# ScalarE's order in the first feed-forward stage of a two-layer attention kernel

## The chip, the cores and the metric

The kernel runs on one core of a Trainium2 chip. The metric is the device time of one execution in microseconds (us); a kernel is judged by the median of its runs. A profiled execution gives the trace from which the rows below are taken.

## The reference, cut to what matters

`x` has 64 batches of 128 tokens with 128 features, `ctx` 64 batches of 77 tokens with 128 features. Two layers, each an attention to `ctx` and a feed-forward, each on a normalised `x` and added to it:

```
x = x + xattn0(layernorm(x), ctx)
x = x + ffn0(layernorm(x))           # the stage that the change touches
x = x + xattn1(layernorm(x), ctx)
x = x + moe1(layernorm(x))           # 8 experts, the two best of each token

def ffn0(x):                         # D = 128, FF = 512
    h = gelu(x @ ternary(W1).T + b1, approximate=False)
    return h @ ternary(W2).T + b2
```

## The kernel before, in words

The kernel has four stages that follow each other, each a block in which every engine has its own hand-written list of instructions, ordered by semaphores: the first attention, the first feed-forward, the second attention with the routing of tokens to experts, and the experts. `x` stays in SBUF (`X`) all the time.

The feed-forward (`feed_forward0`, L813 to L1091) works on 16 groups of 4 batches (512 tokens). For one group g:

- VectorE takes mean and variance (`stats_of`, L932), GpSimd the reciprocal standard deviation (`norm`, L890), VectorE the offset (`offset_of`, L939).
- ScalarE normalises batch by batch, four activations (`normalise`, L1000, its instruction at L1006).
- TensorE transposes the four tiles into `psX` (`transpose_x`, L1045, L1050).
- VectorE cuts off the low bits of the transposed group (`cut`, L966) and subtracts, which gives the low part `xl` (L971); ScalarE copies the cut values as the high part `xh` (`keep_high`, L1009, L1013).
- TensorE multiplies the ternary weights W1 with high and low part, for four chunks c of 128 hidden features (`up`, L1053, L1059 and L1060), into `psU[c]`.
- ScalarE applies GELU with the bias b1 to each chunk (`gelu`, L1015, L1019), into `hT`.
- TensorE multiplies with W2, batch by batch over the four chunks (`down`, L1062, L1068); it waits before the first batch for all four GELUs of the group.
- GpSimd has added b2 to `X` (`add_b2`, L898); VectorE adds the product to `X` (L993).

The groups overlap. TensorE's step g does, for k = 0 to 3, `up` of group g + 1 chunk k and `down` of group g batch k, with the transposes of group g + 2 behind k = 0:

```
for k in range(FC):
    if has(g, 1):
        up(g + 1, 1 - p, k)
    down(g, p, k)
    if k == 0 and has(g, 2):
        transpose_x(g + 2)
```

ScalarE's step g (L1029) does the GELUs of group g + 1, the high part of group g + 2 and the normalisation of group g + 3, in the order GELU 0, GELU 1, normalise 0 and 1, GELU 2, high part, normalise 2, GELU 3, normalise 3. `over_groups` (L863) writes steps 0 to 4 and 11 to 15 out and runs steps 5 to 10 in a hardware loop of two steps each. Ahead of step 0 each engine has a start of its own; ScalarE's normalises groups 0 and 1, keeps the high part of group 0, does the four GELUs of group 0, keeps the high part of group 1 and normalises group 2.

ScalarE's functions come from tables. The load instruction is not written in the kernel; the compiler puts it ahead of the activation that needs it. In the block of the feed-forward it stands at present before the first GELU (L1019). The stage before ends with exponentials and plain copies on ScalarE. While a stage begins, SyncE also starts loading the experts' weights (`W`, L881) and the first contexts of the next attention (L883), for later stages.

The routing stage behind it issues 128 indirect scatters from GpSimd (L1350). The expert stage (L1784 on) is matrix products on TensorE again.

Of the kernel before, what the change touches and what calls it, by code (L numbers as in the profile page):

```python
# [17 lines left out]
ACT = mybir.ActivationFunctionType  # L18
# [40 lines left out]
def later(n, least):  # L59

    return type(n) is not int or n >= least
# [19 lines left out]
def build(nc, x, ctxT, pack, weights, before, tokens, padding, out, phases="ABCD"):  # L81
    with ExitStack() as stack:
# [25 lines left out]
        if "B" in phases:  # L108
            W = sb("W", [128, E, WCOLS])
            next_mv = [sb(f"c_mv{p}", [128, GB, 2]) for p in range(2)]  # L110
            offset1 = sb("c_offset1", [128, B])
            rstd1 = sb("c_rstd", [128, B])
            ctx = sb("c_ctx", [128, 2, GB, KEYS])
            ctx_in = [sem(f"c_ctx_in{p}") for p in range(2)]
            feed_forward0(nc, sem, X, xg, P, halves, epsilons, passed, weights, W, W1r, next_mv, offset1, rstd1, ctx, ctx_in, ctxT)
# [697 lines left out]
def feed_forward0(nc, sem, X, xg, P, halves, epsilons, passed, weights, W, W1r, next_mv, offset1, rstd1, ctx, ctx_in, ctxT):  # L813
# [4 lines left out]
    with ExitStack() as stack:  # L818
        def sb(name, shape, dt=F32):
            return stack.enter_context(nc.sbuf_tensor(name, shape, dt))  # L820
# [8 lines left out]
        offset = [sb(f"b_offset{p}", [128, GB]) for p in range(2)]  # L829
        next_stats = sb("b_next_stats", [128, GB, 6])  # L830
        next_veps = sb("b_next_veps", [128, GB])
        xn = sb("b_xn", [128, GB, D])
        cut = sb("b_cut", [128, GB * S])
        xh = [sb(f"b_xh{p}", [128, GB * S], F32R) for p in range(2)]
# [19 lines left out]
        down_done = sem("b_down_done")  # L854
        x_done = sem("b_x_done")
        offset_done = sem("b_offset_done")
        next_stats_done = sem("b_next_stats_done")
        next_aggr_done = sem("b_next_aggr_done")
        next_veps_done = sem("b_next_veps_done")
# [3 lines left out]
        def over_groups(eng, step):  # L863

            for g in range(5):
                step(g, g % 2)
            with eng.Fori(2, (G - 6) // 2) as h:
                step(2 * h + 1, 1)
                step(2 * h + 2, 0)
            for g in range(G - 5, G):  # L870
                step(g, g % 2)

        def has(g, ahead):

            return type(g) is not int or g + ahead < G

        with nc.Block() as block:
            @block.sync
            def _(sp):
                for e in range(E):  # L880
                    sp.dma_start(W[:, e], weights[e]).then_inc(weights_in, 16)  # L881
                for p in range(2):
                    sp.dma_start(ctx[:, p], ctxT[:, p * GB:(p + 1) * GB, :]).then_inc(ctx_in[p], 16)  # L883
                sp.wait_ge(weights_in, 16 * E)
                for p in range(2):
                    sp.wait_ge(ctx_in[p], 16)
# [111 lines left out]
            @block.scalar  # L998
            def _(act):
                def normalise(g, p, some):  # L1000
                    if some[0] == 0:
                        act.wait_ge(offset_done, g + 1)
                        if later(g, 1):
                            act.wait_ge(xT_done, g)
                    for b in some:
                        nc.scalar.activation(xn[:, b, :], xg(g, b), ACT.Identity, bias=offset[p][:, b:b + 1],  # L1006
                                             scale=rstd[p][:, b:b + 1]).then_inc(xn_done, 1)

                def keep_high(g, p):  # L1009
                    act.wait_ge(cut_done, g + 1)  # L1010
                    if later(g, 2):
                        act.wait_ge(up_done, FC * (g - 1))
                    nc.scalar.copy(xh[p][:], cut[:]).then_inc(xh_done, 1)  # L1013

                def gelu(g, p, c):  # L1015
                    act.wait_ge(up_done, FC * g + c + 1)
                    if later(g, 2) and c == 0:
                        act.wait_ge(down_done, g - 1)
                    nc.scalar.activation(hT[p][:, c, :], psU[c][:], ACT.Gelu, bias=P("b1")[:, c:c + 1]).then_inc(gelu_done, 1)  # L1019

                normalise(0, 0, range(GB))
                keep_high(0, 0)
                normalise(1, 1, range(GB))
                for c in range(FC):
                    gelu(0, 0, c)
                keep_high(1, 1)
                normalise(2, 0, range(GB))

                def step(g, p):  # L1029
                    for c in range(FC):  # L1030
                        if has(g, 1):
                            gelu(g + 1, 1 - p, c)
                        if c == 1 and has(g, 3):
                            normalise(g + 3, 1 - p, (0, 1))
                        if c == 2 and has(g, 2):
                            keep_high(g + 2, p)
                        if c >= 2 and has(g, 3):
                            normalise(g + 3, 1 - p, (c,))
                over_groups(act, step)

            @block.tensor
            def _(pe):
# [1042 lines left out]
```

## Time and profile before

| what | value |
|---|---|
| median of 3 runs | 1012.37 us (1011.15 to 1013.97) |
| the profiled execution, its own time | 1013.01 us |
| its span, first to last instruction | 1011.2 us |
| mean granted TensorE clock | 0.931 of full speed |
| busy: TensorE, VectorE, ScalarE, GpSimd | 876.7, 626.3, 609.8, 667.5 us |
| the feed-forward stage | 389.7 to 501.7 us of the span |

In the rows below, PE is TensorE, PEld its weight loads, DVE VectorE, ACT ScalarE, POOL GpSimd; L1068 is line 1068 of the kernel; `b_` tiles belong to the feed-forward. In a timeline the first number is the start of an instruction in us from the start of the span, the second how long it lasted (of a merged run of equal ones: from the first's start to the last's end), and the bracket tells the idle time of the engine just before it and what ended it. Matmuls are pipelined, so the distance between two starts tells more than a duration.

### The profile page before, as it was taken

Reading aid. Unit: us, or ns where it says so; the run is one execution under the profiler, and the core shown is the slowest. Engines: PE = TensorE matmul, PEld = TensorE weight load, DVE = VectorE, ACT = ScalarE, POOL = GpSimd, SP = SyncE. Lnnn points to the kernel's source line nnn. Section 1 sums busy time; section 2 is a strip of 40 time slices with the busy share of each in tenths; the row PEclk is TensorE's granted clock in tenths of the full one; section 3 lists DMA queues with packets and bytes.
Section 4 is the critical chain, followed back from the end, with each engine's and each line's share of the span. In section 5 each row is a group of like instructions: output and inputs, shape, how many; then the busy total and the mean of one; then the engine's idle time right before and its main releaser. Section 6 shows DMA issues by size and latency. Waiting matters only on the chain. (4 is left out here: it accounts for less than half of the span.)

```text
span 1011.2 us, 23780 instructions
## 1 busy us (share of the span) xinstructions
PE 876.7 (87%) x6119; PEld 786.4 (78%) x6119; DVE 626.3 (62%) x2044; ACT 609.8 (60%) x1292; POOL 667.5 (66%) x598
## 2 busy tenths in 40 slices
PE   5799999999999996999978777754699999999992
PEld 2798888988888984888866566643599999999992
DVE  3678887888888884677557666655145444444441
ACT  2656666667666664777487777751365555555560
POOL 4746666667576545455317777777388888888875
PEclk9879999999999999999998778766699999999996
DMA  7445556556554525000022222222155555555543
GB/s 204 131 126 138 145 151 153 154 154 155 137 154 133 153 57 201 1 1 1 25 68 86 85 81 78 81 79 88 45 72 68 70 73 71 70 69 72 72 61 28
DMA packets 125484, 95.89 MB, mean 95 GB/s; under 512 B 31777, under 2 KB 117794, under 8 KB 125282
## 3 DMA queue, kind: packets, MB, share of 16 engines
q1 hardware_dynamic: 100354, 76.78, 28.5%
q0 software_dynamic: 24960, 18.11, 13.3%
q10 hardware_dynamic: 128, 0.53, 0.2%
q8 instruction: 16, 0.26, 0.1%
q14 instruction: 26, 0.21, 0.1%
HBM read 56.95 MB, written 40.69 MB: 97 GB/s over the span
## 5 line engine op out<-in xcount | busy, mean ns | idle before, releaser
L1876 POOL DMA_INDIRECT out<-d_y,d_numbers x144 | 226.2, 1571 | 60.6 <-issue 38.2
L733 PEld LDWEIGHTS a_psO<-a_vx,a_probsT 128*128 128x128 f32 x1280 | 158.7, 197 | 29.0 <-POOL a_vx L387 14.5
L733 PE MATMUL a_psO<-a_vx,a_probsT 128*128 128x72 f32 x1280 | 166.0, 279 | 15.4 <-POOL a_vx L387 15.0
L374 POOL TENSOR_TENSOR a_kbd<-a_kfour,par 128x1232 fp32r<-128x1232 f32 x64 | 143.2, 2269 | 54.5 <-DMA a_kfour<-k_parts 51.1
L1942 ACT ACTIVATE d_hT<-d_psU,d_w 128x256 f32<-128x256 f32 x288 | 130.5, 474 | 66.7 <-PE d_psU L1982 62.4
L1991 PEld LDWEIGHTS d_psY<-d_w,d_hT 128*128 128x128 f32 x1152 | 151.0, 192 | 7.3
L1350 POOL DMA_INDIRECT rows<-c_drow,c_slot x128 | 124.0, 968 | 42.6 <-issue 38.5
L1991 PE MATMUL d_psY<-d_w,d_hT 128*128 128x128 f32 x1152 | 151.6, 275 | 0.0
L1982 PE MATMUL d_psU<-d_xT,d_w 128*128 128x256 f32 x576 | 149.9, 384 | 0.9 <-ACT d_xT L1936 0.9
L472 DVE TENSOR_REDUCE a_most<-a_psS 128x8 f32<-128x616 f32 x128 | 101.2, 791 | 36.4 <-PE a_psS L708 36.1
L611 ACT ACTIVATE a_probs<-a_shifted 128x616 f32<-128x616 f32 x128 | 91.4, 714 | 49.8 <-DVE a_shifted L476 49.6
L1982 PEld LDWEIGHTS d_psU<-d_xT,d_w 128*128 128x128 f32 x576 | 99.6, 193 | 9.5 <-ACT d_xT L1936 1.7
L476 DVE TENSOR_TENSOR a_shifted<-a_psS,a_most 128x616 f32<-128x616 f32 x128 | 102.4, 800 | 6.5
L619 ACT COPY a_probsT<-a_psT 128x640 f32<-128x640 f32 x128 | 88.0, 687 | 26.0 <-PE a_psT L718 24.5
L1906 DVE TENSOR_TENSOR d_yb<-d_psY,d_w 128x256 f32<-128x256 f32 x72 | 30.6, 425 | 112.2 <-PE d_psY L1991 112.2
L718 PE MATMUL a_psT<-par,a_probs 128*128 128x128 f32 x640 | 93.9, 278 | 0.1
L1898 DVE COPY d_w<-W 128x1156 f32 x72 | 57.3, 796 | 41.3 <-issue 41.2
L718 PEld LDWEIGHTS a_psT<-par,a_probs 128*128 128x128 f32 x640 | 80.1, 144 | 0.9 <-issue 0.3
L708 PE MATMUL a_psS<-a_kbd,a_qfour 128*128 128x308 f32 x256 | 72.2, 365 | 8.6 <-DMA a_qfour<-q_parts 3.7
L1068 PEld LDWEIGHTS b_psY<-par,b_hT 128*128 128x128 f32 x512 | 66.4, 193 | 10.3 <-ACT b_hT L1019 6.1
L387 POOL TENSOR_TENSOR a_vx<-a_vrows,par 128x216 f32<-128x216 f32 x80 | 42.8, 569 | 44.7 <-DMA a_vrows<-v_parts 44.7
L1068 PE MATMUL b_psY<-par,b_hT 128*128 128x128 f32 x512 | 69.0, 279 | 1.0 <-ACT b_hT L1019 0.2
(213 smaller groups left out, 1504.5 us busy)
## 6 DMA issues: line engine op xcount, KB each, us to landing
a_qfour<-q_parts SPq DMA_DIRECT2D x128, 128.0 KB, 2.9
a_kfour<-k_parts SPq DMA_DIRECT2D x64, 154.0 KB, 3.3
d_xt<-rows SPq DMA_DIRECT2D x72, 130.0 KB, 2.3
W<-weights SPq DMA_DIRECT2D x8, 578.0 KB, 7.0
X<-x_in SPq DMA_DIRECT2D x16, 256.0 KB, 3.0
q_parts<-a_qh SPq DMA_DIRECT2D x16, 256.0 KB, 3.4
q_parts<-a_ql SPq DMA_DIRECT2D x16, 256.0 KB, 2.4
out<-X SPq DMA_DIRECT2D x16, 256.0 KB
```

The source lines that it names most:

```text
L374: nc.gpsimd.tensor_tensor(kbd[p][:, b].rearrange("p j (h k) -> p j h k", k=KEYS), k4[:, :, b * KEYS:(b + 1) * KEYS].unsqueeze(2).to_broadc ...
L472: nc.vector.tensor_reduce(most[u % 2][:], scores, AX_X, ALU.max).then_inc(max_done, 1)
L476: nc.vector.tensor_tensor(shifted[u % 2][:].rearrange("p (a h k) -> p a h k", a=2, k=KEYS), scores, most[u % 2][:].rearrange("p (a h) -> p ...
L611: nc.scalar.activation(probs[u % 2][:, 0:HH * KEYS], shifted[u % 2][:], ACT.Exp, scale=SCALE).then_inc(exp_done, 1)
L718: last = nc.tensor.transpose(psT[:, c * 128:(c + 1) * 128], probs[u % 2][:, c * 128:(c + 1) * 128], P("ident"))
L733: last = mm(psO[:, half * 128:half * 128 + VALUES], probsT[u % 2][:, c * 128:(c + 1) * 128], vx[p][:, c, 2 * b + half, 0:VALUES], start=c ...
L1068: last = mm(psY[p][:, b * D:(b + 1) * D], hT[p][:, c, b * S:(b + 1) * S], P("W2T")[:, c * D:(c + 1) * D], start=c == 0, stop=c == FC - 1)
L1350: nc.gpsimd.indirect_dma_start(rows, bass.IndirectOffsetOnAxis(ap=slot[p][:, j, b:b + 1], axis=0), drow[p][j][:, b, :], None).then_inc(sen ...
L1876: nc.gpsimd.indirect_dma_start(out, bass.IndirectOffsetOnAxis(ap=numbers[k][:, j:j + 1].bitcast(U32), axis=0), y[k][:, j, :], None, comput ...
L1942: nc.scalar.activation(hT[k % 2][:, c, :], psU[c][:, 0:TT], ACT.Gelu, bias=w[k][:, 2 * FF + c:2 * FF + c + 1]).then_inc(gelu_done, 1)
L1982: mm(psU[c][:, 0:TT], w[(k + ahead) % 4][:, c * 128:(c + 1) * 128], xT[(k + ahead) % 2][:], start=True, stop=True).then_inc(up_done, 1)
L1991: done = mm(psY[k % 2][:, j * D:(j + 1) * D], hT[k % 2][:, c, j * 128:(j + 1) * 128], w[k][:, FF + c * D:FF + (c + 1) * D], start=c == 0, ...
```

## The change

In the feed-forward, on ScalarE alone: a GELU of one column (bias column 0 of `b1` into a new tile `first_gelu`) is put ahead of the first normalisation, so that the first activation of the stage is a GELU; the high part of group 1 is copied between the second and the third GELU of group 0, not behind the fourth; and in every step normalise 2 goes from before GELU 3 to behind it. ScalarE waits at the end for the event of the small GELU.

```
--- before.py
+++ after.py
@@ -829,6 +829,7 @@
         offset = [sb(f"b_offset{p}", [128, GB]) for p in range(2)]
         next_stats = sb("b_next_stats", [128, GB, 6])
         next_veps = sb("b_next_veps", [128, GB])
+        first_gelu = sb("b_first_gelu", [128, 1])
         xn = sb("b_xn", [128, GB, D])
         cut = sb("b_cut", [128, GB * S])
         xh = [sb(f"b_xh{p}", [128, GB * S], F32R) for p in range(2)]
@@ -854,6 +855,7 @@
         down_done = sem("b_down_done")
         x_done = sem("b_x_done")
         offset_done = sem("b_offset_done")
+        table_loaded = sem("b_table_loaded")
         next_stats_done = sem("b_next_stats_done")
         next_aggr_done = sem("b_next_aggr_done")
         next_veps_done = sem("b_next_veps_done")
@@ -1018,12 +1020,14 @@
                         act.wait_ge(down_done, g - 1)
                     nc.scalar.activation(hT[p][:, c, :], psU[c][:], ACT.Gelu, bias=P("b1")[:, c:c + 1]).then_inc(gelu_done, 1)
 
+                nc.scalar.activation(first_gelu[:], P("b1")[:, 0:1], ACT.Gelu).then_inc(table_loaded, 1)
                 normalise(0, 0, range(GB))
                 keep_high(0, 0)
                 normalise(1, 1, range(GB))
                 for c in range(FC):
                     gelu(0, 0, c)
-                keep_high(1, 1)
+                    if c == 1:
+                        keep_high(1, 1)
                 normalise(2, 0, range(GB))
 
                 def step(g, p):
@@ -1034,9 +1038,10 @@
                             normalise(g + 3, 1 - p, (0, 1))
                         if c == 2 and has(g, 2):
                             keep_high(g + 2, p)
-                        if c >= 2 and has(g, 3):
-                            normalise(g + 3, 1 - p, (c,))
+                        if c == 3 and has(g, 3):
+                            normalise(g + 3, 1 - p, (2, 3))
                 over_groups(act, step)
+                act.wait_ge(table_loaded, 1)
 
             @block.tensor
             def _(pe):
```

## Rows read from the trace of the kernel before

**Rows 1.** Busy time by stage: us, PE, PEld, DVE, ACT, POOL (x instructions), PEclk, DMA share, GB/s
```profile
389.70:501.70 112.00, 103.24 (x717) 91.46 (x717) 71.66 (x325) 75.21 (x145) 57.25 (x78) 0.98 0.12 46
...
715.70:968.00 252.30, 250.94 (x1711) 234.96 (x1712) 117.42 (x324) 145.81 (x332) 200.77 (x131) 0.98 0.53 69
```

**Rows 2.** Who waited for whom, 389 to 500 us: total us, times, longest
```profile
PEld b_psY L1068 <- ACT b_hT L1019: 6.1, 12, 0.6
```

**Rows 3.** Timeline of ScalarE, 392 to 404 us: start, us, engine, line, operation [idle before]
```profile
392.74 1.65 ACT L1006 ACTIVATE b_xn<-X,b_offset,b_rstd 128x128 f32<-128x128 f32 x4 [6.58 <-DVE b_offset L943]
...
396.69 1.65 ACT L1006 ACTIVATE b_xn<-X,b_offset,b_rstd 128x128 f32<-128x128 f32 x4 [0.20 <-DVE b_offset L943]
398.36 1.28 ACT L1019 ACT_TABLE_LOAD   x1
399.65 2.42 ACT L1019 ACTIVATE b_hT<-b_psU,par 128x512 f32<-128x512 f32 x4
401.94 0.63 ACT L1013 CAST b_xh<-b_cut 128x512 fp32r<-128x512 f32 x1
402.45 1.66 ACT L1006 ACTIVATE b_xn<-X,b_offset,b_rstd 128x128 f32<-128x128 f32 x4
```

**Rows 4.** Timelines of VectorE and TensorE, 399 to 412 us
```profile
399.26 0.69 DVE L966 TENSOR_SCALAR b_cut<-b_psX 128x512 uint32<-128x512 uint32 x1 [1.31 <-PE b_psX L1050]
399.99 0.69 DVE L971 TENSOR_TENSOR b_xl<-b_psX,b_cut 128x512 fp32r<-128x512 f32 x1
...
402.63 0.50 PE L1059 MATMUL b_psU<-b_xh,W1r 128*128 128x512 f32 x1 [3.40 <-ACT b_xh L1013]
...
404.31 1.06 PE L1050 MATMUL b_psX<-par,b_xn 128*128 128x128 f32 x4
...
410.15 0.48 PE L1059 MATMUL b_psU<-b_xh,W1r 128*128 128x512 f32 x1
...
410.69 1.05 PE L1068 MATMUL b_psY<-par,b_hT 128*128 128x128 f32 x8
411.58 0.61 PE L1050 MATMUL b_psX<-par,b_xn 128*128 128x128 f32 x4
```

**Rows 5.** Timelines of TensorE and its weight loads, 430 to 443 us
```profile
430.00 0.60 PE L1050 MATMUL b_psX<-par,b_xn 128*128 128x128 f32 x4
...
433.39 0.39 PE L1060 MATMUL b_psU<-b_xl,W1r 128*128 128x512 f32 x1
...
434.42 0.48 PE L1059 MATMUL b_psU<-b_xh,W1r 128*128 128x512 f32 x1
...
435.15 0.97 PEld L1068 LDWEIGHTS b_psY<-par,b_hT 128*128 128x128 f32 x8 [0.45 <-ACT b_hT L1019]
...
436.14 0.60 PE L1050 MATMUL b_psX<-par,b_xn 128*128 128x128 f32 x4
...
441.66 0.97 PEld L1068 LDWEIGHTS b_psY<-par,b_hT 128*128 128x128 f32 x8 [0.58 <-ACT b_hT L1019]
...
442.65 0.60 PE L1050 MATMUL b_psX<-par,b_xn 128*128 128x128 f32 x4
```

**Rows 6.** Timeline of ScalarE, 434 to 435.5 us
```profile
434.03 0.49 ACT L1006 ACTIVATE b_xn<-X,b_offset,b_rstd 128x128 f32<-128x128 f32 x1
434.43 0.67 ACT L1019 ACTIVATE b_hT<-b_psU,par 128x512 f32<-128x512 f32 x1
434.99 0.48 ACT L1006 ACTIVATE b_xn<-X,b_offset,b_rstd 128x128 f32<-128x128 f32 x1
```

**Rows 7.** Busy time and granted clock (PEclk) of three short stretches, columns as above
```profile
389.70:394.40 4.70, 2.29 (x9) 1.61 (x9) 2.58 (x17) 1.65 (x4) 1.45 (x4) 1.00 0.78 271
...
404.30:407.40 3.10, 3.10 (x15) 2.91 (x14) 1.96 (x7) 1.53 (x4) 1.17 (x1) 0.52 0.00 0
...
715.70:724.60 8.90, 7.79 (x18) 5.09 (x18) 2.27 (x3) 3.68 (x7) 2.90 (x4) 0.50 0.31 75
```

**Rows 8.** One line's instructions: GpSimd's scatters of the routing stage
```profile
L1350 POOL DMA_INDIRECT rows<-c_drow,c_slot x128: 954/958/1192, 530.7 to 711.5; - x128
```

More of the change, by code:

```diff
@@ L831, in feed_forward0 @@
         next_veps = sb("b_next_veps", [128, GB])
+        first_gelu = sb("b_first_gelu", [128, 1])
         xn = sb("b_xn", [128, GB, D])
@@ L856, in feed_forward0 @@
         offset_done = sem("b_offset_done")
+        table_loaded = sem("b_table_loaded")
         next_stats_done = sem("b_next_stats_done")
@@ L1019, in gelu @@
                     nc.scalar.activation(hT[p][:, c, :], psU[c][:], ACT.Gelu, bias=P("b1")[:, c:c + 1]).then_inc(gelu_done, 1)
+                nc.scalar.activation(first_gelu[:], P("b1")[:, 0:1], ACT.Gelu).then_inc(table_loaded, 1)
                 normalise(0, 0, range(GB))
@@ L1025, in _ @@
                     gelu(0, 0, c)
-                keep_high(1, 1)
+                    if c == 1:
+                        keep_high(1, 1)
                 normalise(2, 0, range(GB))
@@ L1036, in step @@
                             keep_high(g + 2, p)
-                        if c >= 2 and has(g, 3):
-                            normalise(g + 3, 1 - p, (c,))
+                        if c == 3 and has(g, 3):
+                            normalise(g + 3, 1 - p, (2, 3))
                 over_groups(act, step)
+                act.wait_ge(table_loaded, 1)
             @block.tensor
```

## Prediction

> **What bounds the kernel now.** I read the windows by stage first. The feed-forward, the only stage that the change touches, lasts from 389.7 to 501.7 us, and TensorE is busy for 103.2 of its 112.0 us, ScalarE for 75.2 [rows 1]. So TensorE is the bound there, and only what shortens one of its gaps can pay. Next the waits: the one that repeats is the weight load of the down product on the GELU, 12 times, 6.1 us in total [rows 2]. That sum tells how often and where, not what it costs, since a part of each weight load would have run ahead anyway. Then the timelines: of the start on ScalarE [rows 3], of the start on TensorE and VectorE [rows 4], and of two steady steps on both engines [rows 5, 6]. They show three losses, and the change has a part for each.
>
> Names used: G0 to G3 are the four GELUs of a step, K the copy of the high part, N2 and N3 the third and fourth normalisation, T(g) the start of group g's transposes.
>
> **Part 1, the table load at the start.** Behind the second group's normalisation, which ends at 396.69 + 1.65 = 398.34, ScalarE loads the table at 398.36, and G0 begins at 399.65 [rows 3]: 1.29 us on the path, since TensorE has already finished group 0's projection and then idles 3.40 us up to 402.63 [rows 4]. The new one-column GELU goes ahead of the first normalisation. There ScalarE idles 6.58 us up to 392.74 [rows 3]; the other engines begin this stage at about 389.7, so some 3.0 us of cover stand against 1.28 for the load and at most 0.48 (a whole 128-column normalisation [rows 6]) for the activation. I cost them at nothing; if the cover were gone, they would cost up to 1.8 us once. A second load would be needed only if the normalisations dropped the GELU table. They don't now: they alternate with 64 GELUs, and no load stands among them. The wait added at the end comes due long after its event, and nothing is queued behind it.
>
> A page is worth weighing here. Between the load's start and G0 lie 1.29 us, and 0.02 between the normalisation's end and the load [rows 3]. The Trainium skill, "ScalarE: Activation LUTs", section What ACT_TABLE_LOAD costs, puts a drain of about 1380 ns on top of the load, 2.66 us in all. By that the path would shed 2.66, and the sum would be 1.4 us larger; the row shows no drain, so I don't add it.
>
> **Part 2, the second high part between G1 and G2.** The copy stands behind G3 now, at 401.94, and TensorE's next projection starts right behind it at 402.63. I walk the new order with the old durations. Four GELUs in 2.42 us, one of about 0.67, are 0.58 apart. G0 398.36, G1 398.94. K waits for the cut, which VectorE finishes at 399.26 + 0.69 = 399.95 [rows 4], so K starts at 399.99, with about 0.5 us of ScalarE idle before it. K to the next instruction is 0.51 (401.94 to 402.45 [rows 3]): G2 400.50, G3 401.08, its end 401.76. The four normalisations of group 2 start at 401.66 and end 1.66 later, at 403.32. K ends at 400.6 and the low part at 399.99 + 0.69 = 400.68 [rows 4], so TensorE's projection goes at about 400.72 instead of 402.63. T(2) came 0.20 behind its normalisations (402.45 + 1.66 = 404.11 against 404.31 [rows 3, 4]) and now comes at 403.52: **0.8 us** gained. The table alone, with K left behind G3, would give 1.3 for T(2); moving K gives about 0.5 of it back, because G2 and what follows queue behind its wait, and buys TensorE an idle stretch of 1.5 us in place of 3.4. Bounds of this term: 0.5 to 1.3.
>
> **The clock behind that idle.** From 404.3 to 407.4 the granted clock is 0.52, the lower of its two levels (1.2 and 2.4 GHz) [rows 7], after the 3.40 us of idle. T(2) to T(3) takes 411.58 - 404.31 = 7.27 us [rows 4]. A step without a stall takes 5.86 (next part), so the low clock costs 1.4. In the new order TensorE idles 1.5 us, works, and idles twice more for under 1 us each. Earlier in the stage it idled 2.4 us within a stretch granted 1.00 throughout [rows 7], and no fall followed. I take it that the clock holds: **1.4 us**; bounds 0 and 1.4, nearest to the row at 1.00. The Trainium skill, "TensorE: Matmul & The Clock Gate", Part 1, says that the chip judges activity on a beat of its own, so that the same kernel can meet different phases. By that the fall could come again, and the sum would lack this term; it is a rival below.
>
> **Part 3, nothing between K and G3.** In a steady step (T at 430.00) N2 starts at 434.03 and G3 at 434.43: G3 comes 0.40 us late by it [rows 6]. The down product needs all four GELUs, and its weight load waits 0.45 up to 435.15 [rows 5]. What the stall costs I read from a step that has none: from the projection to the down product 410.15 to 410.69 is 0.54, from there to T 0.89 [rows 4]; with the stall 434.42 to 435.15 is 0.73 and to T 0.99 [rows 5]. So 0.19 + 0.10 = 0.29 of the step's 6.14. With G3 at 434.03 it ends at 434.70, just where the weight load's idle starts (435.15 - 0.45), so all but some 0.01 goes: a step of 5.86. G3 could not start sooner than the projection of chunk 3, which ends at 433.39 + 0.39 = 433.78 [rows 5]; there is 0.25 to spare. N2 takes G3's place, and N3 keeps its own: it ended at 434.99 + 0.48 = 435.47, or T + 5.47, against transposes due at T + 5.86. N2 and N3 have no other hurry: GpSimd's add of b2 needs N3, which doesn't move.
>
> There are twelve such steps, 1 to 12, which are also the 12 waits of [rows 2]. Six are written out (6.14 each, gain 0.28). Six are in the hardware loop, with a longer period (436.14 to 442.65 is 6.51) and a longer wait, 0.58 [rows 5]; that is over 0.40, so they can give all of N2's slot, less a remnant: 0.39. What is late next there is K, for which the projection waits; that stays. 6 x 0.28 + 6 x 0.39 = **4.0 us**; bounds 12 x 0.28 = 3.4 and 12 x 0.40 = 4.8.
>
> **The sum.** 0.8 + 1.4 + 4.0 = 6.2 us, by bounds 3.9 to 7.5. Nothing behind the stage should take it back. The routing stage runs at the pace of GpSimd's 128 scatters, from 530.7 to 711.5 us [rows 8], and keeps that whatever TensorE does; the expert stage is TensorE's (250.9 of 252.3 us [rows 1]); both only start sooner. The profiled execution took 1013.01 us (span 1011.2 and 1.8 around it), so it would take 1006.8. It lies 0.6 over the median of the three runs, 1012.37, and against that median I forecast **1006.2 us**.
>
> **The rivals.**
> (a) *The clock falls again.* TensorE still idles 2.5 of about 4.3 us there. Then the middle term goes: 4.8 gained, 1007.6. For: a fall can't be tied to one idle length by these rows. Chance 0.15.
> (b) *The transposes take the wait over.* If two normalisations in a row behind G3 end 0.4 us or more later than I think, or VectorE's offset does, the down product's stall moves to the transposes, and only the start pays: 2.2 gained, 1010.2. Against: N3 keeps its slot and has 0.39 in hand. Chance 0.10.
> (c) *The expert stage meets the clock sooner.* Its first 8.9 us, 715.7 to 724.6, are granted 0.50 [rows 7]. If the earlier start meets the rise up to 6 us sooner in the work, half of that, 3 us, is gained on top: 1003.2. Chance 0.04.
> (d) *Slower: it meets the rise later.* Each microsecond more at the lower level costs half of one in this bound stage. It decides from (6.2 + 3.0) / 0.5 = 18 us on; with 20 us, 10 us are lost: 1016.2. Only a low stretch more than twice that of rows 7 would do it. Chance 0.03.
> (e) *The early GELU doesn't keep the table*, and the load stays where it is: parts 1 and 2 then give nothing, part 3 its 4.0: 1008.4. Chance 0.03; with it, or by some other wait that I have not seen, the whole change comes to nothing in another 0.02.
>
> **How the numbers follow.** The forecast has 0.63. A measurement of this kernel can tell about 0.3%, or 3.0 us, from no change; that bound lies at 1009.3. Faster: the forecast, (a), (c) and (e), 0.85. Same: (b) and the last 0.02, 0.12. Slower: (d), 0.03. The forecast's own bounds run from 1004.9 to 1008.5; the runs scatter from 1011.15 to 1013.97, so I add 1 on each side. The range 1003.8 to 1009.5 then holds the forecast, (a) and (e), about 0.8.
>
> **What would show it.** Right: the table load near 390 us and G0 at 398.4; K between G1 and G2 near 400.0; TensorE's idle before its second projection 1.5 us; T(2) near 403.5, T(3) near 409.4, with the clock at 1.00 between; T to T 5.86 in written-out steps and about 6.1 and 5.9 in the loop; the wait of the down product's weight load on the GELU down from 6.1 us to under 1.5; the stage over 6.2 us sooner. Wrong: a new wait of the transposes on the normalisation, a granted clock near 0.5 anywhere in the stage, a second table load before 501 us, or a later stage that has grown by what this one lost.

## The result and the profile after

| | before | after |
|---|---|---|
| median of 6 runs | 1009.96 us (1005.81 to 1013.97) | 1003.07 us (1001.77 to 1004.28) |
| ratio, after to before | | 0.9933, 95% interval 0.9906 to 0.9960 |
| profiled execution, its span | 1013.01, 1011.2 us | 1002.51, 1000.7 us |
| first attention stage | 389.7 us | 384.6 us |
| feed-forward stage | 112.0 us | 106.8 us |
| routing stage up to the experts' first transposes | 217.3 us | 217.2 us |
| the rest | 292.2 us | 292.1 us |

The change is faster by 0.67%, 6.8 us of 1010 by the ratio, where 6.2 us were forecast. The time itself, 1003.07 us, lies 0.7 below the low end of the forecast's range, 1003.8. Not all that the two profiles differ by need come from the change: of the 10.5 us between the two spans, 5.2 lie in the changed stage and 5.1 in the stage ahead of it, whose code is the same.

Busy time by stage of the kernel after, and one short stretch (columns as in [rows 1]):

```profile
384.60:491.40 106.80, 100.76 (x717) 91.38 (x718) 71.84 (x325) 75.18 (x146) 57.23 (x78) 0.98 0.13 49
491.40:708.60 217.20, 150.10 (x884) 119.59 (x884) 125.80 (x776) 135.59 (x385) 147.68 (x166) 0.79 0.27 80
708.60:1000.70 292.10, 271.67 (x1872) 255.35 (x1872) 127.21 (x358) 158.48 (x361) 226.64 (x145) 0.96 0.50 65
390.10:393.50 3.40, 3.32 (x9) 2.15 (x8) 2.56 (x11) 2.56 (x6) 1.91 (x4) 0.50 1.03 423
```

The first three lines answer to [rows 1]: TensorE's busy share of the feed-forward rose from 103.2 of 112.0 to 100.8 of 106.8 us. The last is a clock fall that [rows 7] had elsewhere: 0.50 from 390.1 to 393.5, 5.5 us into the stage, on group 0's projection. In the profile of before it began 14 us in, just ahead of T(2), and lay on T(2) to T(3). Such a stretch at the lower clock is called a fall below. A clock near 0.5 anywhere in the stage was one of the forecast's signs of being wrong.

ScalarE at the start of the kernel after, for [rows 3]:

```profile
384.57 1.28 ACT L1023 ACT_TABLE_LOAD   x1 [3.54 <-PEq L248]
385.87 0.20 ACT L1023 ACTIVATE b_first_gelu<-par 128x1 f32<-128x1 f32 x1
387.62 1.65 ACT L1008 ACTIVATE b_xn<-X,b_offset,b_rstd 128x128 f32<-128x128 f32 x4 [1.55 <-DVE b_offset L945]
390.74 0.62 ACT L1015 CAST b_xh<-b_cut 128x512 fp32r<-128x512 f32 x1 [1.47 <-DVE b_cut L968]
391.56 1.65 ACT L1008 ACTIVATE b_xn<-X,b_offset,b_rstd 128x128 f32<-128x128 f32 x4 [0.21 <-DVE b_offset L945]
393.12 1.24 ACT L1021 ACTIVATE b_hT<-b_psU,par 128x512 f32<-128x512 f32 x2
395.75 0.62 ACT L1015 CAST b_xh<-b_cut 128x512 fp32r<-128x512 f32 x1 [1.39 <-DVE b_cut L968]
396.28 1.26 ACT L1021 ACTIVATE b_hT<-b_psU,par 128x512 f32<-128x512 f32 x2
397.43 1.64 ACT L1008 ACTIVATE b_xn<-X,b_offset,b_rstd 128x128 f32<-128x128 f32 x4
```

The load of ScalarE's table stands at 384.57, 1.30 us ahead of the one-column GELU, and then ScalarE still idles 1.55 us for the offset: the cover held. The drain that the Trainium skill, "ScalarE: Activation LUTs", section What ACT_TABLE_LOAD costs, adds to a load shows here as little as before: load to activation is 1.30 us, where the page would have 2.66. G0 follows the normalisations of group 1 without a gap (they end at 391.56 + 1.65 = 393.21 and G0 starts at 393.12; activations in a row overlap a little in these rows). K waits 1.39 for the cut, between G1 and G2, where the forecast's walk had about 0.5. In an execution of the same kernel without the fall (`after_third`, below) it waited as long as the walk said:

```profile
395.80 0.62 ACT L1015 CAST b_xh<-b_cut 128x512 fp32r<-128x512 f32 x1 [0.52 <-DVE b_cut L968]
```

TensorE at the start, for [rows 4]:

```profile
389.32 0.66 PE L1055 MATMUL b_psX<-par,b_xn 128*128 128x128 f32 x4 [2.42 <-ACT b_xn L1008]
...
391.57 0.77 PE L1064 MATMUL b_psU<-b_xh,W1r 128*128 128x512 f32 x1
...
394.39 0.60 PE L1055 MATMUL b_psX<-par,b_xn 128*128 128x128 f32 x4
396.55 0.48 PE L1064 MATMUL b_psU<-b_xh,W1r 128*128 128x512 f32 x1 [1.56 <-ACT b_xh L1015]
...
397.59 1.16 PE L1073 MATMUL b_psY<-par,b_hT 128*128 128x128 f32 x8 [0.34 <-ACT b_hT L1021]
399.12 0.66 PE L1055 MATMUL b_psX<-par,b_xn 128*128 128x128 f32 x4 [0.37 <-ACT b_xn L1008]
...
405.05 0.60 PE L1055 MATMUL b_psX<-par,b_xn 128*128 128x128 f32 x4
```

The idle ahead of the second projection is 1.56 us instead of 3.40, and 0.34 and 0.37 us follow; the forecast had 1.5 and twice under 1. T(1) came late, 5.07 us behind T(0), since the fall was on the projection between them.

A steady step, TensorE and then ScalarE, for [rows 5, 6], and the waits of the weight loads, for [rows 2]:

```profile
422.68 0.60 PE L1055 MATMUL b_psX<-par,b_xn 128*128 128x128 f32 x4
...
427.12 0.48 PE L1064 MATMUL b_psU<-b_xh,W1r 128*128 128x512 f32 x1
...
427.67 1.05 PE L1073 MATMUL b_psY<-par,b_hT 128*128 128x128 f32 x8
428.56 0.60 PE L1055 MATMUL b_psX<-par,b_xn 128*128 128x128 f32 x4
```

```profile
426.19 0.61 ACT L1015 CAST b_xh<-b_cut 128x512 fp32r<-128x512 f32 x1
426.70 0.68 ACT L1021 ACTIVATE b_hT<-b_psU,par 128x512 f32<-128x512 f32 x1
427.28 0.87 ACT L1008 ACTIVATE b_xn<-X,b_offset,b_rstd 128x128 f32<-128x128 f32 x2
```

```profile
PEld b_psX L1055 <- ACT b_xn L1008: 3.4, 2, 2.8
...
PEld b_psY L1073 <- ACT b_hT L1021: 1.4, 4, 0.8
```

T to T is 5.88 (422.68 to 428.56), the down product follows its projection by 0.55, and the transposes follow it by 0.89. G3 at 426.70 starts right behind K. The wait on the GELU fell from 6.1 us in 12 places to 1.4 in 4. The wait of the transposes on the normalisation, 3.4 us in 2 places, belongs to T(0), which had 2.8 of it before too, and to T(2), 0.56, which is new; the steps have none.

### The profile page after: what moved, and what is told of

It is laid out like the page before. It is cut to its first block and busy times, and to the rows that moved or that the text cites. A ratio compares the mean times of both kernels' runs of the same rounds, so it can differ in the third digit from the quotient of the medians.

```text
span 1000.7 us, 23782 instructions
## 1 busy us (share of the span) xinstructions
PE 870.4 (87%) x6119; PEld 782.6 (78%) x6119; DVE 625.6 (63%) x2044; ACT 609.6 (61%) x1293; POOL 667.6 (67%) x598
## 5 line engine op out<-in xcount | busy, mean ns | idle before, releaser
L733 PEld LDWEIGHTS a_psO<-a_vx,a_probsT 128*128 128x128 f32 x1280 | 156.3, 194 | 28.5 <-POOL a_vx L387 13.2
L733 PE MATMUL a_psO<-a_vx,a_probsT 128*128 128x72 f32 x1280 | 163.5, 276 | 14.2 <-POOL a_vx L387 13.2
L1911 DVE TENSOR_TENSOR d_yb<-d_psY,d_w 128x256 f32<-128x256 f32 x72 | 30.6, 425 | 112.0 <-PE d_psY L1996 112.0
L1941 ACT COPY d_xT<-d_psX 128x256 f32<-128x256 f32 x72 | 26.8, 372 | 68.6 <-PE d_psX L1978 68.6
```

The source lines that it names most:

```text
L733: last = mm(psO[:, half * 128:half * 128 + VALUES], probsT[u % 2][:, c * 128:(c + 1) * 128], vx[p][:, c, 2 * b + half, 0:VALUES], start=c ...
```

## The experiments

**The three parts alone and in pairs.** The edits are those of the change. All times by stage, "T(2) into the stage" among them, are read from the one profile of each kernel; the ratios are of whole runs, against the kernel before.

`order_only`, the third part alone:

```diff
-                        if c >= 2 and has(g, 3):
-                            normalise(g + 3, 1 - p, (c,))
+                        if c == 3 and has(g, 3):
+                            normalise(g + 3, 1 - p, (2, 3))
```

> Kernel before, with normalise 2 moved behind GELU 3 in every step and nothing else. My theory (three separate parts): the twelve periods T(3) to T(15), 75.1 us before and 71.2 after, fall to 71.2 here too; T(0) to T(3) stays at the start's own 15.7 to 17.1; the kernel is 3.8 us faster. Rival 'the start sets the pace': without the early table load the steps stay at 6.14 to 6.5. On the first attention stage (389.7 us before, 384.6 after, same code): if it is chance, this kernel has some value between or around them; if the change's new tile causes it, this kernel, which has no new tile, shows 389 to 390.

Measured: T(3) to T(15) 71.1 us; feed-forward 106.5; first attention stage 383.7. Ratio 0.9959 (0.9931 to 0.9986). The steps need nothing of the start. T(2) comes 14.5 us into the stage, with the fall on the first projection. And this kernel, which has no new tile, has a first stage shorter than that of the kernel after.

`table_only`, the first part alone:

```diff
...
+                nc.scalar.activation(first_gelu[:], P("b1")[:, 0:1], ACT.Gelu).then_inc(table_loaded, 1)
                 normalise(0, 0, range(GB))
...
```

> Kernel before, with the one-column GELU first and nothing else. My theory: the four GELUs start 1.3 us after less (at T(1) minus 0.3), T(1) to T(2) 5.68 falls to about 4.4, unless the clock falls inside it; the periods T(3) to T(15) stay at 75.1; 1.3 us faster, 2.7 if the clock fall behind T(2) goes too. Rival 'the load is hidden anyway' (the GELU waits for something else that comes as late): T(1) to T(2) stays 5.7. First attention stage: by chance anywhere; if the new tile causes the shorter stage, 384 to 385 here.

Measured: T(1) to T(2) 3.87 us, feed-forward 110.1, T(3) to T(15) 75.1, ratio 0.9988 (0.9965 to 1.0011). The load was on the path, by the start's times; the ratio alone does not tell 1.2 us from nothing. T(1) to T(2) came out under the expected 4.4 because a clock fall delayed T(1); counted from the stage's start, T(2) came at 13.6 us, where before had 14.6: 1.0 gained in spite of the fall. The ratio bears on the first stage too. That stage took 382.9 us in the profile, 6.8 under the first profile of before. If this belonged to the kernel, its runs would be 8.7 us faster, with the feed-forward's 1.9; the ratio's interval ends at 3.5.

`high_only`, the second part alone:

```diff
                 for c in range(FC):
                     gelu(0, 0, c)
-                keep_high(1, 1)
+                    if c == 1:
+                        keep_high(1, 1)
```

> Kernel before, with the second high part between GELU 1 and 2 of group 0 and nothing else. My theory: the table load still holds the GELUs back, so K finds the cut done and waits for nothing; TensorE's second projection starts 1.1 us sooner behind T(1), and T(1) to T(2) stays at 5.7, since the normalisations behind the GELUs end at the same time; same total, or 1.4 us faster if TensorE's shorter idle (2.3 us for 3.4) keeps the clock. Rival 'the early high part is what shortened the start': T(1) to T(2) under 5.2.

Measured: T(1) to T(2) 4.73 us, which is what the rival wanted. But here the distance misleads:

```profile
397.36 1.28 ACT L1019 ACT_TABLE_LOAD   x1
398.65 1.27 ACT L1019 ACTIVATE b_hT<-b_psU,par 128x512 f32<-128x512 f32 x2
399.88 0.62 ACT L1013 CAST b_xh<-b_cut 128x512 fp32r<-128x512 f32 x1
400.41 1.26 ACT L1019 ACTIVATE b_hT<-b_psU,par 128x512 f32<-128x512 f32 x2
401.56 1.64 ACT L1006 ACTIVATE b_xn<-X,b_offset,b_rstd 128x128 f32<-128x128 f32 x4
```

The load is still there, K waits for nothing, and the normalisations behind the GELUs still end late. T(2) comes 14.6 us into the stage (403.25 - 388.7), as in the kernel before (14.6 and 14.7 in its first two profiles). T(1) was late by a clock fall on the first projection; ScalarE's chain, which sets T(2) here, hardly sees that (`order_only` and `before_third`, both with the late copy and the same fall, have T(2) at 14.5). So no gain up to T(2), as my theory had it, and from here on T(2) is counted from the stage's start. Ratio 0.9997 (0.9968 to 1.0025).

`table_order`, the kernel after with the second high part put back:

```diff
                 for c in range(FC):
                     gelu(0, 0, c)
-                    if c == 1:
-                        keep_high(1, 1)
+                keep_high(1, 1)
```

> Kernel after, with the second high part put back behind GELU 3. My theory: K no longer stalls ScalarE, so T(1) to T(2) is 4.1 to 4.4 instead of 4.73, but TensorE idles 2.0 us instead of 1.56 ahead of its second projection; as fast as the kernel after, or 0.5 us faster; 5.1 to 6.2 us faster than before. Rival 'the early high part keeps the clock': the granted clock falls to 0.5 behind T(2), T(2) to T(3) is over 7 us, and the kernel is 1 us slower than the kernel after.

Measured: feed-forward 105.3 us, 0.7 less than the kernel after has when its clock holds (106.0, below). ScalarE and TensorE:

```profile
391.50 2.39 ACT L1021 ACTIVATE b_hT<-b_psU,par 128x512 f32<-128x512 f32 x4
393.78 0.61 ACT L1015 CAST b_xh<-b_cut 128x512 fp32r<-128x512 f32 x1
394.29 1.66 ACT L1008 ACTIVATE b_xn<-X,b_offset,b_rstd 128x128 f32<-128x128 f32 x4
```

```profile
391.90 0.60 PE L1054 MATMUL b_psX<-par,b_xn 128*128 128x128 f32 x4
394.45 0.50 PE L1063 MATMUL b_psU<-b_xh,W1r 128*128 128x512 f32 x1 [1.95 <-ACT b_xh L1015]
...
395.01 1.05 PE L1072 MATMUL b_psY<-par,b_hT 128*128 128x128 f32 x8
396.00 0.55 PE L1054 MATMUL b_psX<-par,b_xn 128*128 128x128 f32 x3
```

K costs no wait at 393.78, T(2) comes 4.10 us behind T(1) instead of 4.73 and 13.0 us into the stage; TensorE idled 1.95, and the clock stayed at 1.00 in this execution. So the second part of the change is a loss of 0.6 to 0.7 us where the clock holds, which the early load outweighs. Where the fall lies on the first projection the loss is 0.8 to 0.9: T(2) comes at 13.6 in `table_only`, with the late copy, and at 14.5 in the kernel after, with the early one, which leaves nothing of the early load's gain. The stage shows it: `order_only`, which has the third part alone, takes 106.5 us with that fall, the whole change 106.8. The whole kernel's ratio, 0.9951 (0.9923 to 0.9979), can't resolve that.

`table_high`, the kernel after without its third part (one run and no ratio, as for the other kernels of its round, `before_third`, `after_third` and `best_again`):

> The kernel after without its third part (normalise 2 stays ahead of GELU 3). My theory, parts additive: T(2) 13.7 to 14.5 us into the stage, T(3) to T(15) 75.1, stage 109.9 to 111.0. First attention stage: by chance anywhere.

Measured: T(2) 13.7 us in, T(3) to T(15) 75.1, feed-forward 110.0 with the clock at 1.00 all through; its one execution took 1009.96 us. By stage times the parts add: 4.0 us more than the kernel after with the clock held, which is what the steps gave.

**The same kernels once more.** Nothing edited.

> The kernel before, unchanged. If the length of the first attention stage (382.9 to 389.7 us in six executions of the same code) is chance, this one lies in that span again, anywhere; if it belonged to the kernels, it would be 389.7 within 0.5. Where the low clock falls in the feed-forward's start (14.0 to 18.0 us into it in the first profile of this kernel, 5.5 to 9.0 in another kernel with the same start) is chance too by my theory: any of them, or none. The stage itself: 110.6 to 112.0 us; T(3) to T(15) 75.1.

Measured: first stage 388.1, feed-forward 111.9, the low clock again 14.0 to 17.5 us in; ratio 0.9983 (0.9949 to 1.0018), so the same kernel measures as the same; median 1009.02 (1003.99 to 1013.04, 10 runs) beside 35 runs of the kernel before with 1009.58 (1002.60 to 1017.93).

> The kernel after, unchanged. My theory: T(3) to T(15) 71.2 and the stage 106.0 to 107.5, shorter by 0.7 where the clock holds through the start; first attention stage anywhere in 382 to 391; ratio near 0.994 to 0.995. Rival 'part of the 9.9 us between the first two profiles is a gain elsewhere': first attention stage 384.6 within 0.5 again, ratio under 0.991.

Measured: first stage 386.2, feed-forward 106.8, median 1003.79 (12 runs), ratio 0.9937 (0.9907 to 0.9967). The interval just reaches the rival's values, under 0.991, but its middle is mine, and the first stage is 1.6 us longer than in the first profile of the same kernel, where the rival wanted it within 0.5.

> The kernel before once more, for the length of its first attention stage. Three profiles of kernels with the start of before had 388.1 to 389.7, seven of others 382.9 to 386.2. Chance: this one is as likely under 388 as over it. Rival 'the stage belongs to the kernel in some way': 388 or more again. The feed-forward stage 110.9 to 112.0 either way.

Measured: first stage **382.2** us, the shortest of all, against 389.7 for the same kernel before: its length does not belong to the kernel. The whole execution took 1006.42 us. Its feed-forward:

```profile
382.20:493.00 110.80, 103.46 (x718) 90.92 (x718) 71.61 (x326) 74.97 (x145) 57.24 (x78) 0.98 0.12 47
387.50:390.50 3.00, 3.00 (x8) 2.04 (x8) 2.61 (x11) 1.93 (x5) 1.63 (x2) 0.50 1.02 416
396.50:402.80 6.30, 6.29 (x47) 5.50 (x46) 3.30 (x12) 5.25 (x11) 3.22 (x5) 1.00 0.00 0
```

and its weight loads' wait on the GELU:

```profile
PEld b_psY L1068 <- ACT b_hT L1019: 6.6, 13, 0.6
```

110.8 us, with the fall on the first projection (some 5 us in), T(2) 14.5 us in all the same, and T(2) to T(3) at full clock in 6.19. The wait on the GELU comes 13 times here, and 12 times in [rows 2]: with the clock full between T(2) and T(3), that step has the stall too.

> The kernel after once more. Chance: first attention stage anywhere in 382 to 391. Rival: 382.9 to 386.2 again. Feed-forward stage 106.8 with a clock fall on its first projection, 106.0 without.

Measured: first stage 385.5; whole execution 1003.38; feed-forward 106.0, clock 1.00 throughout; T(2) 13.7 us in; T(2) to T(3) 5.92.

**The clock at the start, and a better order.**

`after_fill_both`. `keep_clock` issues products whose result nobody reads, so that TensorE is busy while it waits; the kernel has some already at the stage's start, and this adds to them:

```diff
-                keep_clock(psU[FC - 1], 9)
+                keep_clock(psU[FC - 1], 15)
...
                 transpose_x(1)
+                keep_clock(psY[1], 6)
```

> The kernel after, with 15 idle-time products in place of 9 ahead of T(0), and 6 more, into a bank that nobody reads, behind T(1). They leave TensorE no idle stretch over 1.5 us at the start. My theory (the low clock at the start follows TensorE's idle time, and costs 0.7 us when it falls on the first projection): no stretch under 1.00 in the first 20 us of the stage; T(2) comes 13.8 us into the stage instead of 14.5; stage 106.0. Rival 'the fall has nothing to do with that idle time': a low stretch all the same, and with it T(2) 14.5 or later, since the extra products then take twice as long.

Measured: no stretch under 1.00, T(2) 13.7 us in, feed-forward 106.0. As expected, but weak: the kernel after without the added fillers had the same in its third profile. Whether the fillers keep the clock, or chance did, stays open. The whole kernel's median is 1005.67 (10 runs), its ratio 0.9959 (0.9926 to 0.9993), no better than the kernel after.

`best`, the kernel after with those fillers and:

```diff
-                    if c == 1:
-                        keep_high(1, 1)
+                keep_high(1, 1)
...
+                        if c == 1 and has(g, 2):
+                            keep_high(g + 2, p)
                         if c == 1 and has(g, 3):
                             normalise(g + 3, 1 - p, (0, 1))
-                        if c == 2 and has(g, 2):
-                            keep_high(g + 2, p)
```

> The kernel after with four edits: the second high part back behind GELU 3, the 15 and 6 extra products, and in every step the high part ahead of normalise 0, where ScalarE idles 0.37 to 0.74 us for the offset. My theory: T(2) 13.0 us into the stage; the loop's long periods of 6.12 fall to 5.88, since the projection no longer waits for the high part; written-out steps stay at 5.87, TensorE being the bound; stage 106.8 - 1.5 - 0.75 = 104.6 us, 7.4 less than before. Rival 'the high part ahead of normalise 0 pushes the normalisations late, and the transposes wait': T to T 6.0 or more in every step, stage 106 or more.

Measured: feed-forward 104.6 us, T(2) 13.0 us in, every period from T(3) on 5.88, the loop's too. ScalarE in the loop:

```profile
427.74 0.69 ACT L1021 ACTIVATE b_hT<-b_psU,par 128x512 f32<-128x512 f32 x1 [1.03 <-PE b_psU L1064]
428.33 0.61 ACT L1015 CAST b_xh<-b_cut 128x512 fp32r<-128x512 f32 x1
429.09 0.88 ACT L1008 ACTIVATE b_xn<-X,b_offset,b_rstd 128x128 f32 x2 [0.15 <-DVE b_offset L945]
429.88 1.27 ACT L1021 ACTIVATE b_hT<-b_psU,par 128x512 f32<-128x512 f32 x2
431.05 0.87 ACT L1008 ACTIVATE b_xn<-X,b_offset,b_rstd 128x128 f32 x2
```

K at 428.33 fills the time in which ScalarE waited for the offset, and normalise 0 waits 0.15. Median 1003.78 (12 runs), ratio 0.9932 (0.9900 to 0.9964). Its profile gave 1.6 us back behind the stage, where the clock fell as the routing stage began (30.6 us to the first scatter, where the kernel before took 29.0); the same kernel again did not. Its windows are second; the third view is of `table_high`, which has neither the fillers nor the new order in the steps:

```profile
488.90:492.50 3.60, 2.78 (x15) 2.19 (x15) 2.31 (x17) 2.24 (x5) 1.21 (x2) 0.82 0.59 166
492.50:496.50 4.00, 4.00 (x20) 2.62 (x18) 0.00 (x0) 2.14 (x5) 0.00 (x0) 0.74 0.48 173
```

```profile
488.90:492.50 3.60, 2.50 (x16) 2.04 (x17) 2.10 (x17) 2.23 (x5) 1.21 (x2) 1.00 0.56 166
492.50:496.50 4.00, 3.58 (x24) 2.78 (x24) 1.29 (x4) 2.74 (x6) 0.00 (x0) 1.00 0.44 173
```

```profile
498.90:502.90 4.00, 4.00 (x20) 2.67 (x18) 0.00 (x0) 2.19 (x5) 0.00 (x0) 0.76 0.47 173
```

> The kernel with the four edits once more. Its first profile had a clock fall in the first microseconds of the routing stage, and 30.6 us from that stage's start to its first scatter where the others mostly have 29.0. If the fall is chance: 29.0 here as likely as not, with the clock at 1.00 there. Rival 'ending the feed-forward sooner brings it about': 30.6 again. Feed-forward stage 104.6.

Measured: feed-forward 104.6 again, 28.9 us to the first scatter, 1000.32 us. The fall at 492.5 is not bound to this version: it came in one of its two profiles, and in `table_high`, at 0.76 and with 30.7 us to the first scatter, without its order. This version's stage is the shortest, 7.4 us under the first profile of before; against the kernel after, the whole runs can't tell the 2.2 us.

## Why the prediction was right and wrong

By stage times of the profiles, in which the first stage's length does not enter ("behind T(2)" is a fall that covers most of T(2) to T(3)):

| kernel | first attention | T(2) into the stage | T(3) to T(15) | feed-forward | clock fall in it |
|---|---|---|---|---|---|
| before | 389.7 | 14.6 | 75.1 | 112.0 | behind T(2) |
| before_again | 388.1 | 14.7 | 75.1 | 111.9 | behind T(2) |
| before_third | 382.2 | 14.5 | 75.0 | 110.8 | first projection |
| high_only | 388.7 | 14.6 | 75.1 | 110.9 | first projection |
| table_only | 382.9 | 13.6 | 75.1 | 110.1 | first projection |
| table_high | 385.1 | 13.7 | 75.1 | 110.0 | none |
| order_only | 383.7 | 14.5 | 71.1 | 106.5 | first projection |
| after | 384.6 | 14.5 | 71.2 | 106.8 | first projection |
| after_again | 386.2 | 14.4 | 71.3 | 106.8 | first projection |
| after_third | 385.5 | 13.7 | 71.3 | 106.0 | none |
| after_fill_both | 385.7 | 13.7 | 71.3 | 106.0 | none |
| table_order | 383.0 | 13.0 | 71.3 | 105.3 | none |
| best | 384.2 | 13.0 | 70.6 | 104.6 | none |
| best_again | 384.6 | 13.0 | 70.6 | 104.6 | none |

*Part 1, the load.* Right. The load of 1.3 us left the path at no cost. T(2) went from 14.5 or 14.6 to 13.0 in `table_order`, 0.2 to 0.3 more than the load. Of that 0.1 is the overlap of G0 with the normalisations ahead of it, which the load between them had prevented; the rest is not explained.

*Part 2, the second high part.* Right in sign and near in size: the forecast let it give back 0.5, it gave back 0.6 to 0.7 (13.0 to 13.7). Parts 1 and 2 together: 0.8 forecast, 0.8 to 0.9 measured where the clock held (13.7). With a fall on the first projection it was nothing (14.5, as in `before_third` and `order_only`). T(1) is late then, K waits 1.39 us for the cut behind it, and G2, G3 and the normalisations queue behind K: in all profiles with the early table and the early K, T(1) to T(2) is 4.73 or 4.74. What the early K was for, a shorter idle stretch that keeps the clock, is not shown: the fall came in two of the three profiles of the kernel after, and `table_order` kept 1.00 with the late K and 1.95 us of idle.

*The clock term.* This term was mis-sized. A fall behind T(2) makes T(2) to T(3) 7.27 us, and the new order without one takes 5.92: 1.35, for 1.4 forecast. But the forecast had compared a step at the low clock with a step without the stall, and so gave all of it to the clock. At full clock the old step takes 6.2, since it has the old stall too: the clock's share is 1.1 (7.27 against 6.19), and 0.3 is a thirteenth step of part 3, where the forecast counted twelve. And the 1.1 is not the change's to gain. The fall is not bound to the 3.4 us of idle: the kernel before had it 14 us in twice and 5 us in once (`before_third`), and so had `order_only`, with the same start, and `high_only`, whose start is the same up to there. It costs the old order 1.1 behind T(2) and nothing on the first projection; it costs the new order 0.8 on the first projection. Idle time may still have a part in it: the three profiles with the added fillers, which cut the idle stretch ahead of T(0) from 2.4 to 1.0 us, have no fall, and eight of the eleven without them have one. By chance alone a split as clean comes about 5 or 6 times in 100, so this is a hint and not shown. The forecast took the 2.4 us of idle ahead of T(0) as a sign of safety, since no fall followed in its trace; in six of the eleven profiles that have this idle stretch one did. Rival (a) was right that the fall can come back, at another place and price. The Trainium skill, "TensorE: Matmul & The Clock Gate", Part 1, says that the beat on which activity is judged does not start anew with a kernel, so that the same kernel meets different phases. These traces agree as far as they go: the kernel before had two outcomes, and so had the kernel after.

*Part 3, the step.* Right: 6.14 to 5.88 written out (forecast 5.86), 6.51 and 6.25 to 6.12 and 5.88 in the loop; T(3) to T(15) went from 75.08 to 71.24, 3.8 us, forecast 4.0, and T(2) to T(3) gave 0.3 more. The remnant in the loop was the wait for K, as named, and `best` took it away.

*The sum.* That 6.2 came near the measured 6.8 is in part luck. The three profiles of the kernel before have 112.0, 111.9 and 110.8, those of the kernel after 106.8, 106.8 and 106.0: on average 5.0 us, and 4.0 to 6.0 by which two one takes; 6.2 were forecast. What the order itself gives, without a fall that costs anything, is 110.8 or 110.9 against 106.0: 0.8 at the start, 0.3 and 3.8 in the steps. The two profiles of the result differ by 5.2. The ratio of whole runs gives 6.8, interval 4.0 to 9.5, and can't decide between these. Nothing came back behind the stage between these two: the rest of the span is 509.5 and 509.3 us. Over all the profiles it lies between 509.3 and 513.0, highest in `best` and `table_high`, where the clock fell as the routing stage began.

*Where it failed: the last step, from the gain to a time.* The measured time is 3.1 us under the forecast; 2.4 of this is the level of the kernel before (1009.96 for 1012.37), 0.7 the gain (6.9 between the medians for 6.2). The forecast took 1012.37, the median of three runs, as the level and added 1 us on each side for the scatter. In 35 runs taken beside the first experiments the kernel before has 1002.62 to 1018.17 and a median of 1009.02; in 35 more, on another chip, 1002.60 to 1017.93 and 1009.58. The three runs lay 3 us high together. Chance can do that: of all sets of three out of the first 35 runs, 7% have a median that high, out of the second 31%. Whether it was only chance stays open, since the chip of the first runs is not on record. Ends taken from three runs and 1 us added are also narrow for a kernel that scatters over 15 us. The level of the result's six runs less 6.2 would have been 1003.8, and 1009.3, the middle of the two large samples, less 6.2 is 1003.1; measured were 1003.07, and 1003.79 in 12 more runs. The first profile of before has the longest first stage of the fourteen: 389.7 us, against 382.2 in another execution of the same kernel.

Part of that scatter is the clock too. Windows of the first 75 us, of the kernel after and then of its second profile:

```profile
0.00:75.00 75.00, 55.50 (x335) 46.12 (x336) 45.03 (x95) 36.58 (x63) 44.58 (x45) 0.93 0.58 157
```

```profile
0.00:75.00 75.00, 59.14 (x297) 48.35 (x298) 42.60 (x88) 32.56 (x56) 41.15 (x44) 0.82 0.53 151
```

At 0.93 VectorE's first add to `x`, with which a group of the first stage ends, came at 69.3 us, at 0.82 at 75.3. In `high_only` the clock was low from 360 to 374 us, near the stage's end, and the group there took 26.4 us, where most kernels have 19.3. That doesn't settle it: `before` and `order_only` had the clock low for the same total in this stage and differ by 6.0 us, 3.7 of it spread over thirteen group periods at full clock. What makes those vary was not found, so the cause of the level's scatter stays open.

## What to carry to other kernels

A gain is read from the stage, and there the waits and slots of one trace gave 4.6 to 4.9 us of it rightly (forecast 4.8, for the start and the steps), while the 1.4 us that hung on a clock fall were mostly chance. A time is read from a level, which needs more than three runs when the kernel has clock falls of its own. Before a trace's total is explained, the stages with unchanged code should be compared: here half the difference lay in one of them. A wait that is moved ahead of other work makes that work depend on it: the early copy cost 0.6 to 0.9 us. An engine that feeds a bound one should issue what the bound engine waits for right behind its own last input, and put work that itself must wait (here the copy) where it would idle anyway.

## What the runs showed of the hardware that was not expected

With identical code, the clock fell to 0.50 at 14 us into the stage or at 5 us (the kernel before), at 5 us or not at all (the kernel after), and one execution in which TensorE idled 1.95 us kept 1.00. What a fall cost depended on who waited for TensorE. On the first projection it cost the old order nothing up to T(2) (14.5 with it; 14.6 and 14.7 with the clock full up to 14.0 us), the early table alone 0.6 (13.6 in `table_only`, 13.0 in `table_order`), and the early table with the early copy 0.8 (14.5 and 13.7). A table load followed by an activation took 1.29 or 1.30 us from start to start in the kernels before, after and `high_only`, on the path or off it.
